# Two small token networks as one sequence over all quads of images

**Profile.** The page is one execution under the profiler, slowest core; times in us unless marked ns, Lnnn a source line. Parts: engine busy times, 40 slices in busy tenths (PEclk is TensorE's granted clock), DMA queues, the critical chain, the costliest instruction groups (busy, mean ns, idle before and its releaser), DMA issues. The chain is left out here.

```text
span 5601.8 us, 103204 instructions
## 1 busy us (share of the span) xinstructions
PE 4716.7 (84%) x38998; PEld 2859.7 (51%) x38998; DVE 3201.9 (57%) x6585; ACT 2851.2 (51%) x5789; POOL 1495.0 (27%) x2262
## 2 busy tenths in 40 slices
PE   4888888884747499999999999669999999999964
PEld 2666666662313255555555555455555555555544
DVE  5777777774544355565555556236555555565622
ACT  3666766662424255555555555225555555555521
POOL 3111111101343423333323232012233332333200
PEclk9999998897879689999999999669999999999966
DMA  1100000000000000000000000000000000000002
GB/s 27 22 2 2 2 2 2 2 2 3 1 1 0 0 1 2 2 2 2 2 2 1 2 2 2 5 0 2 2 2 1 2 2 2 2 2 2 2 4 46
DMA packets 348178, 22.43 MB, mean 4 GB/s; under 512 B 346388, under 2 KB 347700, under 8 KB 347700
## 3 DMA queue, kind: packets, MB, share of 16 engines
q1 hardware_dynamic: 347700, 16.03, 3.9%
HBM read 7.88 MB, written 6.42 MB: 3 GB/s over the span
## 5 line engine op out<-in xcount | busy, mean ns | idle before, releaser
L549 DVE TENSOR_REDUCE L3a_mx<-L3a_r 128x1 f32<-128x512 f32 (+4 forms) x1344 | 773.6, 628 | 425.3 <-PE L3a_r L413 418.3
L549 DVE TENSOR_REDUCE L2a_mx<-L2a_r 128x1 f32<-128x512 f32 (+4 forms) x1344 | 772.9, 627 | 419.7 <-PE L2a_r L413 412.5
L413 PE MATMUL L3a_r<-L3a_vT,L3a_qT 32*128 32x512 f32 (+3 forms) x3488 | 919.7, 538 | 30.0 <-ACT L3a_e L512 17.3
L413 PE MATMUL L2a_r<-L2a_vT,L2a_qT 32*128 32x512 f32 (+3 forms) x3488 | 912.0, 533 | 27.4 <-ACT L2a_e L512 14.7
L392 PE MATMUL L3a_r<-L3a_qT,L3a_vT 32*128 32x512 f32 (+4 forms) x3488 | 785.0, 518 | 15.4 <-ACT L3a_e L512 11.2
L392 PE MATMUL L2a_r<-L2a_qT,L2a_vT 32*128 32x512 f32 (+4 forms) x3488 | 777.4, 513 | 15.6 <-ACT L2a_e L512 11.2
L512 ACT ACTIVATE L3a_e<-L3a_r 128x512 f32<-128x512 f32 (+3 forms) x1344 | 668.2, 569 | 192.0 <-PE L3a_r L392 187.4
L512 ACT ACTIVATE L2a_e<-L2a_r 128x512 f32<-128x512 f32 (+3 forms) x1344 | 667.1, 569 | 185.6 <-PE L2a_r L392 181.4
L413 PEld LDWEIGHTS L3a_r<-L3a_vT,L3a_qT 32*128 32x128 f32 x3488 | 404.1, 192 | 189.4 <-DVE L3a_mx L549 97.2
L413 PEld LDWEIGHTS L2a_r<-L2a_vT,L2a_qT 32*128 32x128 f32 x3488 | 398.8, 190 | 186.9 <-DVE L2a_mx L549 97.2
L1438 POOL TENSOR_SCALAR win_xw<-win_xr,win_rs,win_sh 32x343 f32<-32x343 f32 (+7 forms) x432 | 186.0, 445 | 946.9 <-DVE win_sh L1307 946.8
(11 more groups left out here) (359 smaller groups left out, 7600.8 us busy)
## 6 DMA issues: line engine op xcount, KB each, us to landing
L2a_qT<-L2a_nm SPq DMA_DIRECT2D x768, 0.5 KB, 2.0
L3a_qT<-L3a_nm SPq DMA_DIRECT2D x768, 0.5 KB, 2.0
T<-in_x SPq DMA_DIRECT2D x16, 384.0 KB, 3.8
out<-T SPq DMA_DIRECT2D x16, 384.0 KB, 4.0
win_mq<-win_nmt SPq DMA_DIRECT2D x256, 3.1 KB, 1.7
win_msk<-in_L_conv_pos_emb SPq DMA_DIRECT2D x49, 0.2 KB
L2a_qT<-L2a_nm SPq DMA_DIRECT2D x32, 0.2 KB, 1.8
L3a_qT<-L3a_nm SPq DMA_DIRECT2D x32, 0.2 KB, 1.8
```

Source lines behind the costliest of these rows:

```text
L413: return nc.tensor.matmul(bank_of(x)[:, o:o + c1 - c0], QT_[g0:g0 + C, img % 2, q0:q0 + P], VT[g0:g0 + C, img % 2, c0:c1], start=start, st ...
L549: return nc.vector.tensor_reduce(to, frm, AX.X, ALU.max)
```

**Old kernel.**

- median of three runs: 5601.22 us (5593.69 to 5619.05)
- the profiled execution's own time: 5603.53 us
- its span in the profile: 5601.8 us
- the stage: first load of a parameter to the end of the last GpSimd add: 1290.20 to 1914.09 us
- first transposition of the first network: 1357.6 us
- busy from 1320 to 1915 us: TensorE, VectorE, GpSimd, ScalarE: 348.94, 293.39, 227.75, 223.32 us
- granted TensorE clock from 1357 to 1407 us, and from 1606 to 1660 us: 0.94, 0.52
- TensorE busy from 1606 to 1660 us: 7.33 us

**Reference program.**

```python
def _L1_conv_ref(x, ...):
    def _ln(x, g, b):
        m = jnp.mean(x, axis=-1, keepdims=True)
        v = jnp.mean(jnp.square(x - m), axis=-1, keepdims=True)
        return (x - m) * jax.lax.rsqrt(v + 1e-05) * g + b
    def _mlp(x, W1, b1, W2, b2):                  # 32 -> 128 -> 32
        return jax.nn.gelu(x @ W1 + b1, approximate=False) @ W2 + b2
    dim_in = _ln(time_in + bo_time, g1, be1)
    dim_in = _ln(dim_in + _mlp(dim_in, W1a, b1a, W2a, b2a), g2, be2)
    dim_send = ...                                # a reordering of the tokens
    dim_enc = _ln(dim_send + bo_recv, g3, be3)
    dim_enc = _ln(dim_enc + _mlp(dim_enc, W1b, b1b, W2b, b2b), g4, be4)
```

**Modification.** The loop over pairs of quads becomes one straight sequence of 56 passes (2 networks x 4 quads x 7), with every quad's data in a tile of its own. The first layer multiplies 32 rows at a time, each image's matmul in its own row tile of TensorE and its own PSUM bank. The second layer's weights, the diagonal and the bias have the mean over the channels taken out beforehand, so normalizations 2 and 4 no longer reduce and subtract a mean. The row `bo_time` is loaded first and on a semaphore of its own; the weights are prepared after the first scaling. The first and the last square go to ScalarE, and the last quad's last row operations to VectorE. Of the loops at the end of the diff the first is TensorE's, the second ScalarE's and the last lines are from GpSimd's over the quads.

```diff
-        with nc.Fori(0, NQ // PAIR) as o:
+    STEPS = [(q, i, f) for i in range(2) for q in range(NQ) for f in range(NF)]
+    LNS = [("centre", 0, 1), ("scale", 0, 1)]
+    LNS += [("centre", q, 1) for q in range(1, NQ)]
+    for q in range(1, NQ):
+        LNS.insert(LNS.index(("centre", q, 1)) + (2 if q + 1 < NQ else 1), ("scale", q, 1))
+    for q in range(NQ):
+        LNS += [("scale", q, 2)] + ([("scale", q - 1, 3)] if q else []) + [("centre", q, 3)]
+    LNS += [("scale", NQ - 1, 3)] + [("scale", q, 4) for q in range(NQ)]
...
-        TR = [pb(f"tr{i}", [P, QB]) for i in range(RT_RING)]
-        H = [pb(f"h{i}", [P, QB]) for i in range(RH)]
+        TR = pb("tr", [P, QB])
+        H = [pb(f"h{b}", [P, QB]) for b in range(QD)]
...
+                sp.dma_start(ROW["bo_time"][:], w["bo_time"][None, :].to_broadcast([P, C])).then_inc(time_in, 16)
...
+                for b in range(QD):
+                    wstep(nc.vector.memset(J[b * C:(b + 1) * C, b * C:(b + 1) * C], -1.0 / C))
+                wstep(nc.vector.tensor_tensor(J[:], J[:], k.ident[:], ALU.add))
...
-                    step(nc.vector.tensor_scalar(DG[i][:], k.ident[:], GC[i][:], None, ALU.mult))
+                        wstep(nc.vector.tensor_scalar(DG[i][:], J[:], GC[i][:], None, ALU.mult))
+                        wstep(nc.vector.tensor_reduce(WM[i][:], W2[i][:], AX.X, ALU.add))
+                        wstep(nc.vector.tensor_scalar(WM[i][:], WM[i][:], 1.0 / C, None, ALU.mult))
+                        wstep(nc.vector.tensor_scalar(W2[i][:], W2[i][:], WM[i][:], None, ALU.subtract))
...
+                    nc.tensor.matmul(U[i][:, 1:2], J[:], BB[i][:], start=True, stop=True).then_inc(w_mm, 1)
...
+                def hidden(g):
+                    q, i, f = STEPS[g]
+                    lo, hi = span(f)
+                    pe.wait_ge(tr_read, g + 1)
                     for b in range(QD):
+                        if g:
+                            pe.wait_ge(gelu_done, QD * (g - 1) + b + 1)
                         r = slice(b * C, (b + 1) * C)
-                            nc.tensor.matmul(H[(n0 + n) % RH][:, 0:hi - lo], W1Z[i][b][:],
-                                             XT[s][:, lo:hi], start=True, stop=True).then_inc(h_full, 1)
+                        nc.tensor.matmul(H[b][:, 0:hi - lo], W1[i][r, :], XT[g % RX][r, 0:hi - lo],
+                                         start=True, stop=True).then_inc(h_full, 1)
...
+                for g in range(NG + 3):
+                    if g < NG:
+                        hidden(g)
+                    if g + 1 < NG:
+                        flip(g + 1)
+                    if 0 <= g - 3 < NG:
+                        flip_back(g - 3)
+                    if 0 <= g - 1 < NG:
+                        second(g - 1)
...
+                for g in range(NG + 3):
+                    if g < NG:
+                        if g >= 2:
+                            act.wait_ge(u_full, g - 1)
+                        take_hidden(g, 0)
+                        take_hidden(g, 1)
+                        if g + 1 < NG:
+                            take_flip(g + 1)
+                        take_hidden(g, 2)
+                        take_hidden(g, 3)
+                    if 0 <= g - 2 < NG:
+                        take_z(g - 2)
+                    if 0 <= g - 3 < NG:
+                        take_out(g - 3)
...
+                    square(q, 2)
+                    if q:
+                        square(q - 1, 3)
+                    pool.wait_ge(scaled, SCALED[q, 2] + 1)
+                    nc.gpsimd.tensor_tensor(X[q][:], X[q][:], row("g2"), ALU.mult).then_inc(grown, 1)
+                    pool.wait_ge(grown, q + 1)
+                    nc.gpsimd.tensor_tensor(X[q][:], X[q][:], row("be2"), ALU.add).then_inc(affine, 1)
```

More of the change, by code:

```diff
@@ L618, in token_mlps @@
     NQ = m.NB // QD
-    PAIR = 2 if NQ % 2 == 0 else 1
     QB, TB = 512, 4
@@ L622, in token_mlps @@
     W = NT * QD
+    WIDE = [P, W, C]
     def rows(t):
@@ L628, in span @@
         return QB * f, min(QB * (f + 1), S)
+    STEPS = [(q, i, f) for i in range(2) for q in range(NQ) for f in range(NF)]
+    NG = len(STEPS)
+    LNS = [("centre", 0, 1), ("scale", 0, 1)]
[5 more added lines that the diff above has]
+    LNS += [("scale", NQ - 1, 3)] + [("scale", q, 4) for q in range(NQ)]
+    CENTRED = {x[1:]: n for n, x in enumerate(y for y in LNS if y[0] == "centre")}
+    SCALED = {x[1:]: n for n, x in enumerate(y for y in LNS if y[0] == "scale")}
+    FIRST, FINAL = (0, 1), (NQ - 1, 4)
+    SQUARED = {x: n for n, x in enumerate(y for y in SCALED if y not in (FIRST, FINAL))}
     with ExitStack() as ctx:
@@ L638, in sem @@
             return ctx.enter_context(nc.semaphore(f"{tag}_{name}"))
-        X = [sb(f"x{s}", [P, NT, QD, C]) for s in range(PAIR)]
-        SQ = [sb(f"sq{s}", [P, NT, QD, C]) for s in range(PAIR)]
-        XT = [sb(f"xT{s}", [P, S]) for s in range(PAIR)]
+        X = [sb(f"x{q}", [P, NT, QD, C]) for q in range(NQ)]
+        SQ = [sb(f"sq{i}", [P, NT, QD, C]) for i in range(2)]
         MEAN, VAR, RT, TM = [sb(n, [P, W]) for n in ("mean", "var", "rt", "tm")]
[L644 to L647, removed]
+        RX, RU, RZ = 3, 2, 2
+        XT = [sb(f"xT{i}", [P, QB]) for i in range(RX)]
+        HS = [sb(f"hs{i}", [P, QB]) for i in range(2 * QD)]
+        Z = [sb(f"z{i}", [P, QB]) for i in range(RZ)]
         W1 = [sb(f"w1{n}", [P, HID]) for n in "ab"]
-        W1Z = [[sb(f"w1{n}{b}", [P, HID]) for b in range(QD)] for n in "ab"]
         W2 = [sb(f"w2{n}", [HID, C]) for n in "ab"]
+        WM = [sb(f"wm{n}", [HID, 1]) for n in "ab"]
         B1 = [sb(f"b1{n}", [HID, 1]) for n in "ab"]
@@ L658, in token_mlps, with results, images @@
         B2 = [sb(f"b2{n}", [P, 1]) for n in "ab"]
+        J = sb("j", [P, P])
         ROW = {n: sb(f"row_{n}", [P, C]) for n in ("bo_time", "g2", "be2", "bo_recv", "g4", "be4")}
-        TR = [pb(f"tr{i}", [P, QB]) for i in range(RT_RING)]
-        H = [pb(f"h{i}", [P, QB]) for i in range(RH)]
+        TR = pb("tr", [P, QB])
+        H = [pb(f"h{b}", [P, QB]) for b in range(QD)]
         U = [pb(f"u{i}", [P, QB]) for i in range(RU)]
         OB = pb("ob", [P, QB])
-        LOADS = 2 * (4 * QD + 3) + len(ROW)
-        w_in, w_mm, w_step = sem("w_in"), sem("w_mm"), sem("w_step")
+        LOADS = 2 * (4 * QD + 3) + len(ROW) - 1
+        time_in, w_in, w_mm, w_step, w_ready = [sem(n) for n in ("time_in", "w_in", "w_mm", "w_step", "w_ready")]
+        added, centred, scaled = sem("added"), sem("centred"), sem("scaled")
+        squared, squared_act, sq_read, vec = sem("squared"), sem("squared_act"), sem("sq_read"), sem("vec")
+        affine, grown, stored = sem("affine"), sem("grown"), sem("stored")
+        tr_full, tr_read = sem("tr_full"), sem("tr_read")
+        h_full, gelu_done = sem("h_full"), sem("gelu_done")
+        u_full, z_done = sem("u_full"), sem("z_done")
+        ob_full, x_done = sem("ob_full"), sem("x_done")
+        def results(q, i):
+            return (i * NQ + q + 1) * NF
+        def images(q):
+            return m.T[:, q * QD:(q + 1) * QD].rearrange("p b t c -> p t b c")
         with nc.Block() as block:
@@ L682, in _, with square, row @@
                 for name, t in ROW.items():
-                    sp.dma_start(t[:], w[name][None, :].to_broadcast([P, C])).then_inc(w_in, 16)
-                    n += 1
+                    if name != "bo_time":
+                        sp.dma_start(t[:], w[name][None, :].to_broadcast([P, C])).then_inc(w_in, 16)
+                        n += 1
                 assert n == LOADS
+            @block.gpsimd
+            def _(pool):
+                def square(q, which):
+                    if which in (1, 3):
+                        pool.wait_ge(centred, CENTRED[q, which] + 1)
+                    else:
+                        pool.wait_ge(x_done, results(q, which // 2 - 1))
+                    n = SCALED[q, which]
+                    if n >= 2:
+                        pool.wait_ge(sq_read, n - 1)
+                    nc.gpsimd.tensor_tensor(SQ[n % 2][:], X[q][:], X[q][:], ALU.mult).then_inc(squared, 1)
+                def row(name, n=NT, r=P):
+                    return ROW[name][0:r, None, None, :].to_broadcast([r, n, QD, C])
+                pool.wait_ge(time_in, 16)
+                for q in range(NQ):
+                    nc.gpsimd.tensor_tensor(X[q][:], images(q), row("bo_time"), ALU.add).then_inc(added, 1)
+                    if q >= 2:
+                        square(q - 1, 1)
+                square(NQ - 1, 1)
+                pool.wait_ge(w_ready, 2)
+                for q in range(NQ):
+                    square(q, 2)
[5 more added lines that the diff above has]
+                    nc.gpsimd.tensor_tensor(X[q][:], X[q][:], row("be2"), ALU.add).then_inc(affine, 1)
+                square(NQ - 1, 3)
+                for q in range(NQ - 1):
+                    square(q, 4)
+                    pool.wait_ge(scaled, SCALED[q, 4] + 1)
```

(163 more changed lines are left out.)

163 lines of the change are left out of this document (removed).

**Outcome.** The edit saved 3.9% of the run time.

The changed kernel took 5392.89 us (median of 4 runs, 5376.89 to 5395.48), beside 5610.14 us for the kernel before in the same runs. The ratio is 0.9609, with a 95% interval of 0.9574 to 0.9643. The stage itself, from its first load to the first load of the stage behind it, went from 624.4 to 410.0 us in the traces, so the difference lies there. The forecast was 341. Of all runs told here one was in a slow state, 5471.58 us at a granted clock of 0.831 with the rows of normalization 2 on VectorE; it stands outside that run's ratio but inside its median of four.

What follows compares the result with a forecast made beforehand. It took the stage as bound by TensorE inside networks and by normalizations between them: 36 + 240 + 10 + 50 = 336, plus some 5, gives 341 us; kernel 5318 us, 8 times in 10 between 5290 and 5365.

Steps and rivals of the forecast that it cites:

- The forecast was 341: The whole stage: predicted to take 341 us, 283 less than its 624 before.
- TensorE's pass would fall to about 4.4 us: Inside a network: four first-layer images cost about 1.2 us, not 4, so TensorE's pass falls from 7.14 to about 4.4 us.
- ScalarE's 4.6: Inside a network: ScalarE's operations in one pass, 4 x 0.69 + 0.68 + 2 x 0.59 = 4.6 us.
- with 4.7 a network takes 30 us: Each network: at 4.7 us a pass, six passes and a short one take about 30 us.
- the 240 forecast: The eight networks together: 240 us, without the waits added for normalizations.
- VectorE's 30 us and GpSimd's 25 us per quad and layer: Normalizations: about 30 us of VectorE and 25 us of GpSimd, about level with a network, hidden behind others' networks.
- 10 us of waits: Between networks: a few waits for normalizations stay, 10 us added to the sum.
- not 250: The stretch of the eight networks: 250 us forecast.
- Up to the first network, 36 us: Ahead of the first network: load, add, centre, square, scale and weights take about 36 us instead of 67.
- Behind the last network, 50 us: After the last network: final scalings and row operations of two quads stay open, about 50 us.
- 56 us are dropped from VectorE: Eight normalizations: means taken out by weights drop two 3.49 us VectorE operations from each, 56 us.
- The way in which it could have ended slower: Whole kernel: TensorE stays at half clock and nothing overlaps, stage 760 us, kernel about 5740 us; chance of slower 0.02.

**Why the prediction was wrong.**

The main cause of the measured gain of 217 us is that networks and normalizations of different quads now run together: the stretch of the eight networks fell from 518.0 to 299.2 us, of 624.4 and 410.0 us of the whole stage. TensorE was idle for 169 us of that stretch before and for 69 after; with the first layer put back to 128 rows alone it was idle for 3. That run also shows that row tiles gave nothing here: it took 5392.1 us, against 5392.9. The means taken out by the weights carry 64 us: with the reduction and the subtraction put back the kernel took 5457.0. The rest, about 150 us, is left by difference to the single sequence, its order and the loads that no longer come first (the first network starts 46.3 us after the first load, not 67.4); these were not undone one by one.

The main cause of the miss, 410 us of stage where 341 were forecast, is that VectorE and GpSimd run instead of each other. VectorE operations of 0.21 us lasted up to 7.0 us beside GpSimd, a subtraction of 3.49 us lasted 10.14; above the shortest durations this makes 82 us in sum. With GpSimd's operations cut to a 25th but made as late as the long ones (by a wait for two small loads ahead of each), the period of the normalizations fell from 47 to 31.9 us, and the kernel took 5342.2 us, the stage 353.1. That is 57 of the 69 us of the miss; another 10 lie ahead of the first network, where that run changed nothing.

Point by point:

- That TensorE's pass would fall to about 4.4 us, below ScalarE's 4.6, and that with 4.7 a network takes 30 us: the size was right, and cautious. Seven passes returned after 27.55 us, and four images of the first layer took 1.14 us where they didn't wait. In the run whose GpSimd operations were cut to a 25th, with no wait ahead of them, the eight networks took 237.0 us, against the 240 forecast. The order was not right: TensorE stayed the fuller engine (14.00 of 14 us in the window at 1420 us, ScalarE 12.07), because ScalarE's operations overlap (two Gelu of 0.69 us in a row took 1.27 to 1.35) and their sum was too high.
- That VectorE's 30 us and GpSimd's 25 us per quad and layer are about level with a network of 30 us, so that 10 us of waits stay in all: this is the step that failed. The two were treated as engines that work side by side. They nearly add up, less the 7 us in which two of VectorE's reductions ran beside GpSimd: that makes 48 us, and the period was 47. The networks' stretch was 299.2 us, not 250; with GpSimd's long operations gone and its delay kept it was 252.7.
- Up to the first network, 36 us: it took 46.3. The same step failed; the division and the subtraction of the first mean waited 9.8 us for additions that GpSimd made for later quads.
- Behind the last network, 50 us: it took 64.5, and 54.1 with GpSimd's long operations gone and its delay kept. The last quad's own small operations waited there for GpSimd's rows of the third (3.52 and 6.70 us for two that take 0.21).
- That 56 us are dropped from VectorE by taking out the means: right by the operations' own durations, and worth 64 us in the time. Yet VectorE's busy time rose by 24 us, because its waits for GpSimd are counted as busy (82 us, 6.4 before) and it was given the last quad's rows (7 us).
- The way in which it could have ended slower, TensorE at half clock and nothing overlapped: it did not come. The granted clock was 1.00, the 2.4 GHz level, where networks followed each other, and 0.76 to 0.80 as a mean over the stretches with gaps. Half clock came back behind gaps: after 12 us without work it was 0.50, the 1.2 GHz level, from 1571.4 to 1575 us, and 1.00 again from 1576.5 us on.

The trace of before held the warning. Two of the sixteen divisions of the mean had taken 3.41 us where the others took 0.21, both while GpSimd was adding `bo_time` to the second quad. The first of them, with GpSimd's two additions, the second of which ends at 1337.13:

```profile
1323.30 13.83 POOL L751 TENSOR_TENSOR mlp_x<-T,mlp_row_bo_time 128x3200 f32<-128x3200 f32 x2 [139.39 <-SPq L739]
...
1333.79 3.41 DVE L802 TENSOR_SCALAR mlp_mean<-mlp_mean 128x100 f32<-128x100 f32 x1
```

That kernel otherwise let VectorE wait for each square, so the two hardly met; the change put them beside each other all through the stage.

**What to carry to other kernels.**

Before element-wise work is put side by side on VectorE and GpSimd, count the two as one engine (here only VectorE's reductions ran beside GpSimd unhindered), and look in the profile for a small operation whose mean is far above its shortest instance: its busy time is then a wait. On such a path, work on GpSimd is not free; moving two row operations of 6.95 us a quad to VectorE, where they take 3.49 unhindered, made the stage 13 us shorter in the trace although VectorE was already full. And a part of a change that speeds up an engine which does not set the pace, as the row tiles here, shows in that engine's rows and not in the time. It can count once the pace is set elsewhere: with GpSimd's operations cut to a 25th the networks took 237 us, less than the 326 that they took with the first layer at 128 rows and TensorE full.

**What the runs showed of the hardware that was not expected.**

- VectorE got one turn between two operations of GpSimd that followed each other: three small operations in a row took 3.52, 6.96 and 5.44 us, each ending 0.06 to 0.07 us after a GpSimd operation. A chain of dependent small operations so paid up to one whole GpSimd operation for each link (6.96 us beside one of 6.92).
- It works the other way too: a GpSimd square of one token tile, 0.40 us, took 2.91 us beside a scaling of VectorE.
- A small load on the SyncE queue, waited for and followed by the next, cost 2.8 to 2.9 us each (8.5 us for three, 5.7 for two).
